# Layer norm 2 and the transposes to image layout move into the experts of layer 0

## The chip, the cores and the metric

One core of a Trainium2 chip runs the whole program. The metric is the device time of one execution in microseconds (us); a time that is quoted for a kernel is the median over its runs.

## What is computed

A block of depth two on an image of 128 channels and 48x48 pixels, which is also 2304 tokens of 128 channels. Each layer adds a mixer to its layer norm, then a mixture of experts. The parts near the change:

```python
t = _to_tokens(x)
t = t + _L0_ffn_ref(_ln_t(t), ...)        # out = tokens + sum_e combine_e * (gelu(tokens@w1_e + b1_e)@w2_e + b2_e)
x = _from_tokens(t, x)
x = x + _L1_conv_ref(_ln_c(x), ...)       # four depthwise 3x3 convolutions u, v, Dx, Dy, then 10 diffusion steps
t = _to_tokens(x)
t = t + _L1_ffn_ref(_ln_t(t), ...)

def _ln_c(v, eps=1e-06):
    m = jnp.mean(v, axis=1, keepdims=True)
    s = jnp.var(v, axis=1, keepdims=True)
    return (v - m) / jnp.sqrt(s + eps)
```

There are eight experts with the two best by the router's logits mixed (`combine`). Layer norm 2 is the `_ln_c` in front of `_L1_conv_ref`.

## The kernel before

Each engine has its program written out by hand, in order, with semaphores between them; an engine that waits holds everything behind the wait. `X` holds the tokens (18 tiles of 128 tokens by 128 channels), `XN` the normalised ones, `CT` a channel-major copy, `B[0]` to `B[7]` the eight PSUM banks. Six groups of three tiles (384 tokens, eight image rows) are used outside the experts, five groups of 460 or 462 tokens inside (`EDGES`).

**The experts** (`moe_pe`, `moe_act`, `moe_dve`, `moe_pool`, once for each layer `l`). A unit `u` is one expert for one token group, 40 units in all. PE computes the up product ten units ahead (`up`, as three products of high and low parts), ACT its gelu into `hg`, PE spreads the expert's gates over the partitions (`spread`, three units ahead), DVE multiplies the two (`gate`, into `hs`). For a split unit ACT casts `hs` to its high part (`high`, two units ahead), POOL or, for every fourth unit, DVE subtracts it to get the low part (`low`), and PE forms the down product from three products (`down`). For a whole unit (the first three and the last seven) `down` is one float32 product straight from `hs`. In unit 1 of the next group ACT copies the finished sum to `CT` (`evac`), in unit 2 PE transposes it back to tokens into bank 0 (`back`), and in unit 4 DVE adds it to `X` (`add_out`). In layer 0 DVE takes the statistics for layer norm 2 in unit 6 (`stat`).

PE's order in a unit, and the rule by which a spread waits for a gate three units earlier:

```python
def spread(u):
    if u >= LAG:
        pe.wait_ge(m["hs_ready"], u - LAG + 1)
...
for u in range(UNITS):
    if u + LAG < UNITS:
        spread(u + LAG)
    if u + AHEAD < UNITS:
        up(u + AHEAD)
    if u > E and u % E == 2:
        back(u // E - 1)
    down(u)
back(MG - 1)
```

**Between the experts of layer 0 and the convolutions.** DVE finishes layer norm 2 for all tokens at once (`norm(2)`: seven small operations, a square root on ACT with a table load ahead of it, a reciprocal), then two of three tiles of each group are normalised on DVE, one on ACT. PE transposes each group to image layout (`group_to_ch(2, g)`), with warm-up products (`keep_warm`) in front and between, which compute nothing. ACT copies each from PSUM three times: into the halves of `fstack` (the convolution's stacked operand, cast) and into `fpad` (`evac_ct`). DVE subtracts to get the low halves of `fstack` (`low_f`).

**The convolutions.** PE runs 288 products of 384 columns from `fstack` and `taps`. `uv(g)` gives u and v for group g into banks 4 to 7, and ACT takes them out in `uv_out(g)`. `dxy(g)` gives part of Dx and Dy into banks 0 to 3, and ACT takes them out in `xtaps_out(g)`; dxy(4) has to wait until xtaps_out(2) has freed its banks. DVE computes the other taps of Dx and Dy from `fpad` in `convolve`. In between ACT makes the force (`fdhi`), the first state (`hA`) and the high weights of layer 1 (`split_weights`), after loading the table of the sigmoid. Before, PE's order is uv(0), dxy(2), dxy(3), uv(1), dxy(4), and ACT's is force, state, weights, uv_out(0), xtaps_out(2), xtaps_out(3), uv_out(1). The first diffusion step waits for the last convolution.

Of the kernel before, what the change touches and what calls it, by code (L numbers as in the profile page):

```python
# [17 lines left out]
P = 128  # L18
# [33 lines left out]
SPLIT = 2  # L52


def program(nc, x_d, wq_d, wv_d, bqv_d, dft_d, syn_d, ident_d, identb_d, sel_d, rout_d, w_d, b1_d, b2_d, pick_d,
# [5 lines left out]
    with ctx:  # L61
# [50 lines left out]
        warm = sb("warm", [P, 16])  # L112

# [77 lines left out]
        pd_mul, pd_sum, pd_h = sem("pd_mul"), sem("pd_sum"), sem("pd_h")  # L191
        o_ready, otr_done, x3_ready = sem("o_ready"), sem("otr_done"), sem("x3_ready")
# [38 lines left out]
        def whole(u):  # L231
            return u < 3 or u >= UNITS - 7

        def on_dve(u):
            return not whole(u) and u % 4 == 3

        def on_pool(u):
            return not whole(u) and u % 4 != 3

        def rank(kind, u):  # L240
            return sum(kind(k) for k in range(u + 1))

        def split(u):
            return not whole(u)
# [45 lines left out]
        def _(pool):  # L290
# [4 lines left out]

            def residual(l):
                pool.wait_ge(ln_dve, G * (2 * l + 2))
                pool.wait_ge(ln_act, G * (2 * l + 2))
                for t in (slice(0, T // 2), slice(T // 2, T)):
                    nc.gpsimd.dma_start(flat(X[:, t, :]), flat(XN[:, t, :]), accum_op=ADD).then_inc(moe[l]["res_done"], 16)  # L300

            def moe_pool(l):
                m = moe[l]
                residual(l)
                for u in range(UNITS):
                    if on_pool(u):
                        w = width(u // E)
                        pool.wait_ge(m["hi_ready"], rank(split, u))
# [4 lines left out]
            nc.gpsimd.memset(ones[:, :], 1.0)  # L313
            for e in range(E):
# [75 lines left out]
        def _(act):  # L390
            loads = []

            def std(li):
                act.wait_ge(ln_var, li + 1)
# [11 lines left out]
            def evac_ct(li, g):  # L406
                act.wait_ge(tr_done, G * li + g + 1)
                b, src = g % 2, B[g % 2][:, 0:GN]
                if li == 2:
                    rows = slice(1 + GR * g, 1 + GR * (g + 1))  # L410
                    for h in range(2):
                        nc.scalar.copy(fstack[h][half(h), rows, 1:1 + W], bimg(b)[half(h)])
                    nc.scalar.copy(fpad[:, rows, 1:1 + W], bimg(b)).then_inc(ct_ready, 1)
                elif li == 0:
# [6 lines left out]
            def to_ch(li):  # L421
                act.wait_ge(ln_fac, li + 1)
# [6 lines left out]
            def split_weights(l):  # L429
# [3 lines left out]
                nc.scalar.copy(whi[:, :, :, :], wraw[:, :, :, :]).then_inc(whi_ready, 1)  # L433

# [894 lines left out]
```

## Time and profile before

| what | us |
|---|---|
| median of 3 runs | 438.64 |
| lowest, highest | 437.99, 440.38 |
| the profiled execution, its own time | 439.96 |
| span of the profiled execution | 438.2 |
| PE busy | 409.4 (93%) |
| DVE busy | 341.7 (78%) |
| ACT busy | 217.0 (50%) |
| POOL busy | 137.2 (31%) |

The span runs from the first to the last instruction of the profiled execution; its own time has the launch around it as well. Times in the rows count from the start of the span. PE's busy time counts matrix products whose ends are modelled, so that pipelined products overlap: the pace is read from the distance of their starts.

### The profile page before, as it was taken

What the parts mean: (1) busy time and instruction counts of PE and PEld (TensorE: products, weight loads), DVE (VectorE), ACT (ScalarE), POOL (GpSimd) and SP (SyncE); (2) the same over time, 40 slices, a digit from 0 to 9 for tenths busy, and PEclk for the clock granted to TensorE, in tenths of its full rate; (3) what the DMA queues carried; (4) which work ended last, traced back from release to release, by engine and by line L of the source; (5) the groups of instructions that cost most, each with busy time, mean ns of one, the idle gap of its engine ahead of it and who ended that gap; (6) DMA issues with size and microseconds to landing.
All of it is one profiled execution on the core that took longest, in us unless ns stands there. A gap on an engine that the chain in (4) does not pass through costs nothing.

```text
span 438.2 us, 5833 instructions
## 1 busy us (share of the span) xinstructions
PE 409.4 (93%) x2056; PEld 307.2 (70%) x2056; DVE 341.7 (78%) x592; ACT 217.0 (50%) x524; POOL 137.2 (31%) x147
## 2 busy tenths in 40 slices
PE   0799998999999999998999999999999998999996
PEld 0686886677766899997756666666666696677763
DVE  4954888554666999996999999999999788554553
ACT  1635158577652999662123322332223268577660
POOL 5608821255640000001133233323332501155550
PEclk9999999999999999999999999999999999999999
DMA  8500005000002000002577797777967605000001
GB/s 246 139 1 1 1 1 109 1 0 1 0 1 98 0 1 0 1 0 51 107 129 134 135 166 142 129 128 139 178 118 133 111 1 110 0 0 20 24 19 48
DMA packets 14415, 28.79 MB, mean 66 GB/s; under 512 B 1892, under 2 KB 6959, under 8 KB 14071
## 3 DMA queue, kind: packets, MB, share of 16 engines
q0 software_dynamic: 7776, 22.02, 27.7%
q1 hardware_dynamic: 6092, 6.24, 4.9%
q10 hardware_dynamic: 522, 0.21, 0.2%
q8 instruction: 15, 0.25, 0.2%
q14 instruction: 10, 0.08, 0.1%
HBM read 5.26 MB, written 1.18 MB: 15 GB/s over the span
## 4 chain that ended last, share of the span: by engine, by line
PE 73%; DVE 13%; ACT 7%; DMA 3%; issue 2%; POOL 1%; SPq 0%; ACTq 0%; DVEq 0%
PE B L1187 21%; PE B L1144 10%; PE B L961 6%; PE B L964 5%; PE B L966 5%; PE B L965 5%; PE B L1033 4%; DVE prod L909 3%; PE B L1011 3%; DMA prod<-prod 2%; PE B L1195 2%; PE B L1194 2%; PE B L976 2%; PE B L1079 1%; PE B L1050 1%
## 5 line engine op out<-in xcount | busy, mean ns | idle before, releaser
L1187 PE MATMUL B<-prod,ident 128*128 128x384 f32 x240 | 85.0, 492 | 2.1 <-DVE prod L909 1.8
L368 POOL DMA_DIRECT2D prod<-prod x40 | 33.9, 852 | 150.2 <-DVE prod L909 141.0
L309 POOL TENSOR_TENSOR hlo<-hs,hhi 128x460 fp32r<-128x460 f32 (+1 forms) x44 | 52.4, 1190 | 69.8 <-ACT hhi L456 69.8
L724 DVE TENSOR_TENSOR hs<-hg,B 128x460 f32<-128x460 f32 (+1 forms) x80 | 49.1, 631 | 26.7 <-PE B L1011 26.5
L450 ACT ACTIVATE hg<-B,b 128x460 f32<-128x460 f32 (+1 forms) x80 | 51.3, 645 | 32.6 <-PE B L966 28.6
L1187 PEld LDWEIGHTS B<-prod,ident 128*128 128x128 f32 x240 | 43.8, 189 | 33.2 <-DVE prod L909 8.2
L1144 PE MATMUL B<-fstack,taps 128*128 128x384 f32 x288 | 52.9, 344 | 0.0
L1144 PEld LDWEIGHTS B<-fstack,taps 128*128 128x128 f32 x288 | 52.0, 188 | 0.0
L909 DVE TENSOR_TENSOR prod<-hA,stepc 128x2304 f32<-128x2304 f32 (+1 forms) x20 | 42.5, 2156 | 4.9 <-issue 3.8
L961 PE MATMUL B<-ident 128*128 128x128 f32 x336 | 44.7, 286 | 0.9 <-POOL X L363 0.9
L909 DVE TENSOR_TENSOR prod<-hB,stepc 128x2304 f32<-128x2304 f32 (+1 forms) x20 | 42.5, 2156 | 1.5 <-ACT hB L585 0.7
L961 PEld LDWEIGHTS B<-ident 128*128 128x128 f32 x336 | 41.6, 200 | 2.0 <-POOL X L363 1.1
L964 PE MATMUL B<-chi,whi 128*128 128x460 f32 (+1 forms) x80 | 40.7, 509 | 0.8 <-ACT hg L450 0.3
L456 ACT CAST hhi<-hs 128x460 fp32r<-128x460 f32 (+1 forms) x60 | 34.0, 570 | 0.0
L966 PE MATMUL B<-chi,wlo 128*128 128x460 f32 (+1 forms) x80 | 29.8, 372 | 0.0
L965 PE MATMUL B<-clo,whi 128*128 128x460 f32 (+1 forms) x80 | 29.6, 370 | 0.0
L1011 PE MATMUL B<-combT,sel 72*128 72x460 bf16 (+1 forms) x80 | 28.8, 368 | 0.8 <-DVE hs L724 0.8
L579 ACT COPY hB<-B 128x8 f32<-128x8 f32 x30 | 5.2, 173 | 48.5 <-PE B L1187 48.3
L1187 PE MATMUL B<-XN,ident 128*128 128x384 f32 x80 | 29.1, 487 | 0.0
L976 PE MATMUL B<-ident,XN 128*128 128x128 f32 x72 | 14.0, 313 | 14.4 <-ACT XN L403 14.3
L1194 PE MATMUL B<-fdhi,identr 128*128 128x384 f32 x60 | 25.6, 427 | 0.0
L964 PE MATMUL B<-hhi,whi 128*128 128x460 f32 (+1 forms) x60 | 24.4, 407 | 0.5 <-POOL hlo L309 0.5
(188 smaller groups left out, 762.9 us busy)
## 6 DMA issues: line engine op xcount, KB each, us to landing
prod<-prod POOLq DMA_DIRECT2D x40, 384.0 KB, 4.4
XN<-XN POOLq DMA_DIRECT2D x10, 384.0 KB, 4.5
X<-XN POOLq DMA_DIRECT2D x4, 576.0 KB, 6.4
wraw<-w_in SPq DMA_DIRECT2D x2, 1024.0 KB, 9.1
X<-x_in SPq DMA_DIRECT2D x6, 192.0 KB, 5.2
dft<-dft_in SPq DMA_DIRECT2D x1, 850.5 KB
out<-X SPq DMA_DIRECT2D x3, 256.0 KB, 2.3
syn<-syn_in SPq DMA_DIRECT2D x1, 567.0 KB
```

Source lines behind the costliest of these rows:

```text
L309: nc.gpsimd.tensor_tensor(hlo[:, u % 4, 0:w], hs[:, u % 4, 0:w], hhi[:, u % 4, 0:w].bitcast(f32), SUB).then_inc(m["lo_pool"], 1)
L450: nc.scalar.activation(hg[:, u % AHEAD, 0:w], B[4 + u % 2][:, 0:w], ACT.Gelu, bias=b1[:, l, u % E:u % E + 1]).then_inc(m["gelu_done"], 1)
L724: tt(hs[:, u % 4, 0:w], hg[:, u % AHEAD, 0:w], sbank(u)[:, 0:w], MUL).then_inc(m["hs_ready"], 1)
L909: return tt(out, state, co, MUL)
L961: mmul(B[b][:, 0:P], ident[:, :], ident[:, :], start=True, stop=True)
L964: mmul(out, ahi, bhi, start=start, stop=False)
L965: mmul(out, ahi, blo, start=False, stop=False)
L966: return mmul(out, alo, bhi, start=False, stop=stop)
L1011: mmul(sbank(u)[:, 0:width(u // E)], sel[:, u % E, :], combT[:, mcol(u // E)], start=True, stop=True).then_inc(m["spread_done"], 1)
L1144: last = mmul(bimg(bank), taps[:, h, k, first + q, :], src, start=(q == 0 and k == 0), stop=(q == n - 1 and k == 1))
L1187: ins = mmul(B[g][:, 0:GN], ident[:, :], pslot(c, k)[:, h:h + GN], start=False, stop=last)
L1194: mmul(B[g][:, 0:GN], identr[:, :], fdhi[:, gcol(g)], start=True, stop=False)
```

## The change

Layer norm 2 is done group by group, with the experts' token groups, inside the experts of layer 0. For each of the first four groups, DVE adds the result in unit 3 of the next group (in both layers; before in unit 4), takes statistics in unit 4, the variance in unit 5 (`spread_of`) and the normalisation in unit 6 (`normal`); POOL raises the variance to the power -0.5 (`rstd`) in place of ACT's square root and DVE's reciprocal. After its down product in unit 7, PE transposes one image group (`to_state`), into bank 0; DVE copies it to `fpad` (`state_copy`) and ACT casts its halves to `fstack` (`state_halves`), both in unit 7. The last group is finished under the first convolutions. Units 5, 6 and 7 of groups 1 to 4 of layer 0 become whole, nine of which were split. The warm-up products and the table of the square root between experts and convolutions go; ACT takes uv_out(0) ahead of the force, and uv_out(1) ahead of xtaps_out(2); PE runs uv(1) ahead of dxy(2).

The diff, cut to its core:

```diff
+NTH = (0, 1, None, 2)
@@ helpers @@
-        def whole(u):
-            return u < 3 or u >= UNITS - 7
+        def whole(l, u):
+            return u < 3 or u >= UNITS - 7 or (l == 0 and u > E and u % E in (5, 6, 7))
@@ POOL @@
+            def rstd(g):
+                t = mtiles(g)
+                pool.wait_ge(ln2_var, g + 1)
+                nc.gpsimd.tensor_tensor(lnt[:, 7, t], lnt[:, 4, t], minus_half[:, 0:t.stop - t.start],
+                                        ALU.pow).then_inc(ln2_rstd, 1)
...
                 for u in range(UNITS):
-                    if on_pool(u):
+                    if l == 0 and u > E and u % E == 6:
+                        rstd(u // E - 1)
+                    if on_pool(l, u):
...
+                if l == 0:
+                    rstd(MG - 1)
@@ ACT @@
+            def state_halves(j):
+                act.wait_ge(fpd_ready, j + 1)
+                if j == 0:
+                    act.wait_ge(pads_done, 1)
+                rows = slice(1 + GR * j, 1 + GR * (j + 1))
+                for h in range(2):
+                    last = nc.scalar.copy(fstack[h][half(h), rows, 1:1 + W], bimg(j // 5)[half(h)])
+                last.then_inc(fst_ready, 1)
...
                     if u % E == 1 and u > E:
                         evac(u // E - 1)
+                    if l == 0 and u > E and u % E == 7:
+                        state_halves(u // E - 1)
                 evac(MG - 1)
+                if l == 0:
+                    state_halves(4)
+                    state_halves(5)
...
             moe_act(0)
-            load_table(ACT.Sqrt)
-            std(2)
-            act.wait_ge(pads_done, 1)
-            to_ch(2)
             load_table(ACT.Sigmoid)
-            act.wait_ge(ct_ready, 3 * G)
+            uv_out(0)
+            act.wait_ge(fpd_ready, G)
...
-            uv_out(0)
+            uv_out(1)
             xtaps_out(2)
             xtaps_out(3)
             dxy_out(0)
-            uv_out(1)
@@ DVE @@
+            def normal(g):
+                dve.wait_ge(dve_step, chain[0])
+                dve.wait_ge(ln2_rstd, g + 1)
+                for t in range(mtiles(g).start, mtiles(g).stop):
+                    last = ts(XN[:, t, :], X[:, t, :], lnt[:, 6, t:t + 1], lnt[:, 7, t:t + 1], SUB, MUL)
+                last.then_inc(ln2_x, 1)
+
+            def state_copy(j):
+                rows = slice(1 + GR * j, 1 + GR * (j + 1))
+                dve.wait_ge(ftr_done, j + 1)
+                nc.vector.tensor_copy(fpad[:, rows, 1:1 + W], bimg(j // 5)).then_inc(fpd_ready, 1)
...
                     gate(u)
-                    if u >= 1 and on_dve(u - 1):
+                    if u >= 1 and on_dve(l, u - 1):
                         low(u - 1)
-                    if u > E and u % E == 4:
+                    if u > E and u % E == 3:
                         add_out(u // E - 1)
-                    if u > E and u % E == 6 and l == 0:
-                        stat(u // E - 1)
+                    if l == 0 and u > E:
+                        if u % E == 4:
+                            stat(u // E - 1)
+                        if u % E == 5:
+                            spread_of(u // E - 1)
+                        if u % E == 6:
+                            normal(u // E - 1)
+                        if u % E == 7:
+                            state_copy(u // E - 1)
+                if l == 0:
+                    for j in range(3):
+                        low_f(j)
                 add_out(MG - 1)
                 if l == 0:
-                    link(stat(MG - 1))
+                    stat(MG - 1)
+                    spread_of(MG - 1)
+                    normal(MG - 1)
+                    low_f(3)
+                    state_copy(4)
+                    state_copy(5)
...
-            norm(2, 1e-6)
...
-            for g in range(3):
-                low_f(g)
-            convolve(0, 0, 1)
-            low_f(3)
-            convolve(0, 1, 2)
+            convolve(0, 0, 2)
             low_f(4)
             low_f(5)
@@ PE @@
+            def to_state(j):
+                pe.wait_ge(ln2_x, min(j + 1, MG))
+                for k in range(GT):
+                    last = tr(btile(j // 5, k), XN[:, GT * j + k, :], ident[:, :])
+                last.then_inc(ftr_done, 1)
...
                     down(u)
-                back(MG - 1)
+                    if l == 0 and u > E and u % E == 7:
+                        to_state(u // E - 1)
+                if l:
+                    back(l, MG - 1)
...
             moe_pe(0)
-            keep_warm(18)
-            for g in range(4):
-                group_to_ch(2, g)
-                keep_warm(3)
...
-            for r in range(3):
-                last = convolve(4, 0, 0, 0, TAPS, range(3 * r, 3 * r + 3))
-                if r < 2:
-                    group_to_ch(2, 4 + r)
-            last.then_inc(cpe_done, 1)
+            convolve(4, 0, 0, 0, TAPS, range(3))
+            back(0, MG - 1)
+            convolve(4, 0, 0, 0, TAPS, range(3, TAPS)).then_inc(cpe_done, 1)
             convolve(5, 0, 1, 0, TAPS).then_inc(cpe_done, 1)
-            pe.wait_ge(ct_ready, 3 * G)
+            to_state(4)
+            to_state(5)
+            uv(1)
+            pe.wait_ge(fst_ready, G)
+            pe.wait_ge(fpd_ready, G)
             dxy(2)
             dxy(3)
-            uv(1)
             dxy(4)
```

How the rows stand, at the places that the prediction speaks of. In brackets are the semaphores that a row waits for. First DVE in layer 0, before: gates 13 to 17 (the `hs` rows), with the statistics of group 0 and the subtraction of unit 15.

```order
L724 TENSOR_TENSOR hs<-hg,B7 128x462 [waits spread_done0,gelu_done0]
L724 TENSOR_TENSOR hs<-hg,B3 128x462 [waits spread_done0,gelu_done0]
L742 BN_STATS stats<-X 128x6 [waits x_out0]
L742 BN_STATS stats<-X 128x6 x2
L724 TENSOR_TENSOR hs<-hg,B6 128x462 [waits spread_done0,gelu_done0]
L724 TENSOR_TENSOR hs<-hg,B7 128x460 [waits spread_done0,gelu_done0]
L729 TENSOR_TENSOR hlo<-hs,hhi 128x462 [waits hi_ready0]
L724 TENSOR_TENSOR hs<-hg,B3 128x460 [waits spread_done0,gelu_done0]
```

The same place with the change, from gate 14 on.

```order
L777 TENSOR_TENSOR hs<-hg,B3 128x462 [waits spread_done0,gelu_done0]
L749 TENSOR_SCALAR XN<-X,lnt 128x128 [waits ln2_rstd,dve_step]
L749 TENSOR_SCALAR XN<-X,lnt 128x128 x2
L777 TENSOR_TENSOR hs<-hg,B6 128x462 [waits spread_done0,gelu_done0]
L755 COPY fpad<-B0 128x8x48 [waits ftr_done]
L777 TENSOR_TENSOR hs<-hg,B7 128x460 [waits spread_done0,gelu_done0]
L777 TENSOR_TENSOR hs<-hg,B3 128x460 [waits spread_done0,gelu_done0]
```

The normalisation now stands between gates 14 and 15, and the copy, which waits for PE's transposes, between gates 15 and 16. PE at that place with the change, from the spread of unit 18 to the down product of unit 16:

```order
L1084 MATMUL B6<-combT,sel 128x460 [waits hs_ready0]
L1018 MATMUL B5<-chi,whi 128x460 [waits gelu_done0]
L1019 MATMUL B5<-clo,whi 128x460
L1020 MATMUL B5<-chi,wlo 128x460
L1106 MATMUL B1<-hs,wraw 128x462 [waits hs_ready0]
L1075 MATMUL B0<-ident,XN 128x128 [waits ln2_x]
L1075 MATMUL B0<-ident,XN 128x128 x2
L1084 MATMUL B7<-combT,sel 128x460 [waits hs_ready0]
L1018 MATMUL B4<-chi,whi 128x460 [waits gelu_done0]
L1019 MATMUL B4<-clo,whi 128x460
L1020 MATMUL B4<-chi,wlo 128x460
L1018 MATMUL B2<-hhi,whi 128x460 [waits lo_pool0]
```

The down product of unit 15 is one whole product, and the transposes (L1075) stand between it and the spread of unit 19, which waits for gate 16. Next DVE where the second group's result is added, before:

```order
L724 TENSOR_TENSOR hs<-hg,B3 128x460 [waits spread_done0,gelu_done0]
L729 TENSOR_TENSOR hlo<-hs,hhi 128x460 [waits hi_ready0]
L737 TENSOR_TENSOR X<-X,B0 128x512 [waits acct_done0]
L724 TENSOR_TENSOR hs<-hg,B6 128x460 [waits spread_done0,gelu_done0]
L724 TENSOR_TENSOR hs<-hg,B7 128x460 [waits spread_done0,gelu_done0]
```

and with the change:

```order
L790 TENSOR_TENSOR X<-X,B0 128x512 [waits acct_done0]
L777 TENSOR_TENSOR hs<-hg,B3 128x460 [waits spread_done0,gelu_done0]
L782 TENSOR_TENSOR hlo<-hs,hhi 128x460 [waits hi_ready0]
L795 BN_STATS stats<-X 128x6 [waits x_out0]
L795 BN_STATS stats<-X 128x6 x3
```

The add (L737, now L790) stood behind gate 20 and the subtraction of unit 19; now it stands ahead of both.

## Rows read from the trace of the kernel before

**Rows 1.** Windows: busy us and count by engine, granted clock, DMA share, GB/s.

```profile
78.00:137.00 59.00, 57.59 (x260) 40.31 (x259) 33.98 (x66) 35.77 (x67) 26.19 (x22) 1.00 0.00 1
147.50:200.70 53.20, 53.20 (x300) 53.07 (x299) 48.88 (x60) 43.16 (x73) 0.00 (x0) 1.00 0.00 1
374.40:433.40 59.00, 57.63 (x260) 40.37 (x259) 31.43 (x52) 35.85 (x66) 26.18 (x22) 1.00 0.06 16
```

**Rows 2.** The chain of waits around the seam: start us, us, what.

```profile
133.87 3.10 PE B L1033 x8
...
147.77 1.09 PE B L1144 x6
```

**Rows 3.** Timeline of PE, start of layer 0's experts: the spreads of three units.

```profile
82.56 0.36 PE L1011 MATMUL B<-combT,sel 72*128 72x462 bf16 x1
...
84.16 0.36 PE L1011 MATMUL B<-combT,sel 72*128 72x462 bf16 x1
...
85.62 0.37 PE L1011 MATMUL B<-combT,sel 72*128 72x462 bf16 x1
```

**Rows 4.** Groups of layer 0's experts: busy us, mean ns, idle before, releasers.

```profile
L309 POOL TENSOR_TENSOR hlo<-hs,hhi 128x460 fp32r<-128x460 f32 x13 | 15.5, 1189 | 12.1 <-ACT hhi L456 12.1
L724 DVE TENSOR_TENSOR hs<-hg,B 128x460 f32<-128x460 f32 x24 | 14.8, 630 | 6.9 <-PE B L1011 6.8
...
L456 ACT CAST hhi<-hs 128x460 fp32r<-128x460 f32 x17 | 9.6, 569 | 0.0
```

**Rows 5.** Timeline of PE: three transposes and the product behind them.

```profile
121.46 0.55 PE L1050 MATMUL B<-ident,CT 128*128 128x128 f32 x3 [0.25 <-ACT CT L460]
121.77 0.46 PE L964 MATMUL B<-hhi,whi 128*128 128x460 f32 x1
```

**Rows 6.** Groups between 137 and 204 us: DVE's low halves, ACT's state halves.

```profile
L842 DVE TENSOR_TENSOR fstack<-fpad,fstack 64x384 fp32r<-64x384 f32 x12 | 6.7, 556 | 1.1 <-ACT fpad L413 0.9
L412 ACT CAST fstack<-B 64x384 fp32r<-64x384 f32 x12 | 5.7, 472 | 0.4 <-PE B L976 0.3
```

**Rows 7.** Timeline of PE near unit 31: a wait for POOL.

```profile
127.47 0.47 PE L964 MATMUL B<-hhi,whi 128*128 128x460 f32 x1 [0.23 <-POOL hlo L309]
```

**Rows 8.** Timeline of DVE: an add, then layer norm 2 after the experts.

```profile
96.53 0.55 DVE L737 TENSOR_TENSOR X<-X,B 128x384 f32<-128x384 f32 x1 [0.48 <-PE B L1050]
...
139.01 0.87 DVE L742 BATCH_NORM_STATS2 stats<-X 128x6 f32<-128x128 f32 x4
...
140.72 0.17 DVE L637 TENSOR_SCALAR lnt<-lnt 128x18 f32<-128x18 f32 x1
...
141.48 3.17 DVE L643 TENSOR_SCALAR XN<-X,lnt 128x128 f32<-128x128 f32 x12
```

**Rows 9.** POOL by line: ns min/median/max, first and last start us, forms.

```profile
L349 POOL TENSOR_TENSOR cstlo<-par,csthi x1: 301/301/301, 4.8 to 4.8; 128x56 fp32r<-128x56 f32 x1
...
L328 POOL TENSOR_SCALAR part<-partb,pick x4: 912/921/926, 17.9 to 44.2; 3x256 f32<-3x256 bf16 x2, 72x256 f32<-72x256 bf16 x2
...
L340 POOL TENSOR_TENSOR taps<-both,csthi x2: 3187/3190/3192, 5.2 to 14.3; 128x1792 fp32r<-128x1792 f32 x2
```

**Rows 10.** Timeline of PE: the convolution products.

```profile
150.35 50.27 PE L1144 MATMUL B<-fstack,taps 128*128 128x384 f32 x276
```

**Rows 11.** Timeline of ACT beside the convolutions.

```profile
152.62 1.28 ACT L399 ACT_TABLE_LOAD   x1
...
154.02 2.58 ACT L518 ACTIVATE fdhi<-fpad 128x384 fp32r<-128x384 f32 x6
...
160.96 2.75 ACT L534 ACTIVATE stepc<-B,bnt 64x384 f32<-64x384 f32 x4
163.73 0.47 ACT L542 COPY stepc<-B 64x384 f32<-64x384 f32 x1
```

**Rows 12.** Timeline of PE: warm-up records at the start and in the seam.

```profile
18.23 8.20 PE L961 MATMUL B<-ident 128*128 128x128 f32 x56
...
138.08 4.18 PE L961 MATMUL B<-ident 128*128 128x128 f32 x36
```

More of the change, by code:

```diff
@@ L229, in btile, with on_dve, on_pool, rank @@
             return B[b][:, P * k:P * (k + 1)]
-        def whole(u):
-            return u < 3 or u >= UNITS - 7
[L234 to L244, printed above, removed]
+        def whole(l, u):
+            return u < 3 or u >= UNITS - 7 or (l == 0 and u > E and u % E in (5, 6, 7))
+        def on_dve(l, u):
+            return not whole(l, u) and u % 4 == 3
+        def on_pool(l, u):
+            return not whole(l, u) and u % 4 != 3
+        def rank(kind, l, u):
+            return sum(kind(l, k) for k in range(u + 1))
+        def split(l, u):
+            return not whole(l, u)
         def mcol(g):
@@ L406, in evac_ct @@
             def evac_ct(li, g):
[L407 to L414, printed above, removed]
+                act.wait_ge(tr_done, G * NTH[li] + g + 1)
+                src = B[g % 2][:, 0:GN]
+                if li == 0:
                     nc.scalar.activation(absx[:, gcol(g)], src, ACT.Abs)
@@ L473, in moe_act @@
                         gelu(u + AHEAD)
[L474 removed]
+                    if u + SPLIT < UNITS and split(l, u + SPLIT):
                         high(u + SPLIT)
@@ L527, in _ @@
             split_weights(1)
-            def uv_out(g):
-                for h in range(2):
-                    k = 2 * g + h
-                    act.wait_ge(cpe_done, k + 1)
-                    for j, buf in enumerate((a_xp, a_ym)):
-                        last = nc.scalar.activation(buf[half(h), gcol(g)], B[4 + k % 4][half(j), 0:GN], ACT.Relu,
-                                                    bias=bbi[half(j), h:h + 1], scale=bsc[half(j), h:h + 1])
-                    last.then_inc(uv_ready, 1)
             def xtaps_out(g):
@@ L1003, in comb_pe, with back @@
                     last.then_inc(combT_done, 1)
+            def back(l, g):
+                m = moe[l]
+                pe.wait_ge(m["acc_ready"], g + 1)
+                if g:
+                    pe.wait_ge(m["x_out"], g)
+                if l == 0 and g >= 2:
+                    pe.wait_ge(fst_ready, g - 1)
+                    pe.wait_ge(fpd_ready, g - 1)
+                t = mtiles(g)
+                for k in range(t.start, t.stop):
+                    last = tr(btile(0, k - t.start), CT[:, P * k:P * (k + 1)], ident[:, :])
+                last.then_inc(m["acct_done"], 1)
+            def to_state(j):
[3 more added lines that the diff above has]
+                last.then_inc(ftr_done, 1)
             def moe_pe(l):
```

82 lines of the change are left out of this document (49 added, 33 removed).

## The prediction

> **What bounds the kernel now.** I began with the table of windows, because it says which engine is full in which stage. In both expert stages PE is busy for 57.6 of 59.0 us, and from 147.5 us to the first diffusion step for all of 53.2 us, at a granted clock of 1.00, where DVE is busy for 48.9 [rows 1]. The only seam between the two is 137.0 to 147.5 us. The chain of waits shows it: the last eight records of the down products end at 136.97, the first convolution starts at 147.77 [rows 2], and 36 warm-up records in between, 4.18 us of PE [rows 12], compute nothing. So PE sets the pace on both sides of the seam, and 10.6 us in it belong to layer norm 2. Anything that moves into the experts must fit beside a full PE; the next reading is therefore PE's own beat there, and the durations on the engines that feed it.
>
> PE's beat is one unit (an expert of a token group). With a split down product it is 1.46 us (84.16 to 85.62), with a whole one 1.60 us (82.56 to 84.16) [rows 3]. Seven products in 1.46 us are 0.21 us each: spread 0.21, up 0.62, down 0.63. A gate takes DVE 0.63 us, the cast of its result ACT 0.57, the subtraction POOL 1.19 [rows 4].
>
> **The change, part by part.** *Nine more whole units* in layer 0: 9 x 0.14 = +1.3 us on PE. *Transposes to image layout*, three sets inside the experts, 0.31 us each by the three transposes whose next product starts 0.31 us later [rows 5]: +0.9 us. (A fourth set is in the tail below.)
>
> *The copy's round trip.* DVE's copy of a state group stands ahead of gate 16 (and 24, 32) and waits for PE's transposes, which stand behind down 15 (23, 31). PE's next product, the spread of unit u+3, waits for that same gate. So PE stands from its transposes on: their flight 0.24 us (0.55 less 0.31 [rows 5]), the copy, the gate 0.63 [rows 4], some 0.03 us of hand-over. The copy isn't in the trace on DVE. ACT's half-height cast of this width, out of PSUM, takes 0.47, DVE's half-height subtraction 0.56 [rows 6]. I take 0.55, as the nearer engine. Sum 1.45 us, three times: +4.4 us.
>
> *The first split unit behind it.* Unit 16 needs its gate's result cast and subtracted before its down product: 0.57 + 1.19 + two hand-overs of 0.05 = 1.86 us, while PE has spread, up and the bias product for 1.05 us. It stands 0.8 us; so does unit 24; unit 32 has no up left and stands 1.45 us. +3.1 us. Units 29 to 31 no longer need POOL, which takes back a stand of 0.2 us there [rows 7].
>
> *The residual add one unit earlier*, in both layers. It now stands ahead of gate 12 and of the subtraction of unit 11, and waits for the transposes that PE runs in unit 10. From their start: flight 0.55 [rows 5], add 0.55 [rows 8], gate 0.63, subtraction as long as the gate, together some 2.4 us; PE has 0.31 + 0.63 + 0.21 + 0.62 = 1.8 us of work. PE stands 0.6 us, in three groups: +1.8 us in layer 0, and +1.8 us in layer 1, which gets nothing for it.
>
> *The last group of layer 0.* From unit 30 on there are no up products, and a whole unit is down to 0.98 us (two of the eight records that took 3.10 us [rows 2], and a spread). Behind the transposes of group 3 DVE has the add 0.6, statistics 0.87, seven small operations 1.0 (139.88 to 140.89), four normalisations 1.1 (12 took 3.17) [rows 8], and four gates of 0.6: 6.0 us. PE has 4.25 us up to its last down product. +1.8 us. Sum for the experts of layer 0: 1.3 + 0.9 + 4.4 + 3.1 - 0.2 + 1.8 + 1.8 = +13.1 us.
>
> *POOL's power* isn't in the trace. It hardly costs less than 0.30 us, a subtraction on 56 columns; far above it stands 0.92 us, an operation with a factor on 256 columns [rows 9]. For three or four columns I take 0.35. In the groups it is hidden: from PE's transposes in unit 10 DVE is through gate 15 after 6.4 us (flight, add, four gates, subtraction, statistics, small operations, three normalisations), and PE asks for it after 7.7 (0.31 + 0.63 + 2.06 + 1.46 + 2 x 1.60). In the last group 30 convolution products cover it. At 0.92 it adds 0.6 at most. On POOL the first operation of a large form took no longer than the second, 3187 to 3192 ns for both [rows 9]. The Trainium skill (GPSIMD Engine Reference, Instruction dispatch) speaks against the change here: the first call of a freshly loaded GpSimd kernel pays a code load of about 6 us without a row of its own. By the row the sum stays as it is; by that rule, if a power counts as such a kernel, it would be an estimated 4.5 us larger, once.
>
> *The tail.* Before, from the last down product, 136.97, to the end of the convolutions, 200.62: 63.65 us. 276 of the products take 50.27 us, 0.182 each [rows 10]. After the change, counted from the last down product: transposes 0.31, flight 0.24, copy 0.55, then the low halves of groups 0 and 1 (four of about 0.5 [rows 6]) before the first product may start, at 3.05 us. So 7.5 us of the seam go. Then 288 products, 52.4 us, and the last group's transposes with two more sets to image layout, 1.1 us. But ACT gets a queue in front of the copies that free PE's banks for dxy(4). It starts the last two state halves at 11.2 us (the transposes at 10.66, flight, copy), ends them at 13.1 (four casts of 0.47 [rows 6]); then table load and warm-up 1.4 (152.62 to 154.02), uv_out(0) 2.75, forces, state and weights 6.94 (154.02 to 160.96), uv_out(1) 2.75, and the four copies of xtaps_out(2), 0.47 each [rows 11]: 28.9 us. PE reaches dxy(4) 68 products after 10.66 us, at 23.1, and stands 5.8 us. Before, xtaps_out(2) stood ahead of uv_out(1) and uv(1) ran in that place. The tail takes 3.05 + 52.4 + 1.1 + 5.8 = 62.3 us: -1.35 us.
>
> **Sum:** 13.1 - 1.35 + 1.8 = +13.55 us. The profiled execution took 439.96 us for a span of 438.2, so this one would take 453.5; it lies 1.3 us above the median of the three runs shown, 438.64, and against that median the forecast is **452.2 us**.
>
> **The rivals.** *The clock drops.* The stand of 5.8 us at dxy(4), with the warm-up products gone from this stage, may cost PE its higher level. At the start, after PE had stood for its input, 56 warm-up records took 8.20 us; 36 in the seam took 4.18 [rows 12], which makes 6.5 for 56: one return from 1.2 to 2.4 GHz costs 1.7 us. Time 453.9, or 455.6 if it falls in the 2.7 us before the first convolution too. Against it: none of the stages of rows 1 reads below 1.00. The Trainium skill (TensorE: Matmul & The Clock Gate, Part 1) has an idle PE fall back to half clock; no row here shows it for such a stand.
>
> *The waits cost nothing* (the other side). If DVE's lead of up to three gates swallowed the round trips, and ACT were ready at dxy(4), only 1.3 + 0.9 - 0.2 us would be added and 7.1 us go: 433.5 us. This is decided where PE reaches the spread of unit 19: faster if gate 16 is done by then. For it: before, the add waited for transposes too, and stood beside a full PE. Against it: that wait had two units of PE between it and the transposes; this gate stands behind a copy that needs the unit just ended.
>
> *Only ACT's queue is shorter* than its rows, and dxy(4) doesn't stand: 446.4 us. For it: the stand is the difference of two long sums; against it, the rows carry no waits.
>
> *The power is slow.* Beyond some 1.6 us (0.35 and the 1.3 to spare) it stands in front of gates 15, 23 and 31; in the last group all of it counts, in the tail what goes beyond 1.5. At 2 us: 3 x 0.35 + 1.65 + 0.5 = 3.2, 455.4 us; at 3 us 460. For it: a power is more than an add.
>
> **How the numbers follow.** Forecast 0.47, clock 0.29, power 0.09, ACT's queue 0.09, no cost 0.06. The range 446 to 456 takes in the first two, ACT's queue and the bounds of the copy (0.47: -0.3 us in all) and of the power (+0.6), and leaves out the last case and most of the slow power. A change under 0.5%, about 2.2 us, can't be told from none here. Faster 0.05, same 0.03 (most of the stands hidden), slower 0.92.
>
> **What would show it.** PE waiting some 1.4 us for a gate after each of the first three sets of image transposes, then for POOL; layer 1's experts at 60.8 instead of 59.0 us; the first convolution 3 us after the last down product; one stand of nearly 6 us before dxy(4), released by ACT. It is wrong if the experts of layer 0 take under 66 us, or the time comes out under 446.

## The result and the profile after

The changed kernel took **458.77 us** (median of 4 runs, 457.69 to 464.47) beside 438.44 us for the kernel before (4 runs): a ratio of 1.0472, 95% interval 1.0436 to 1.0508, which is slower by 20.3 us. The forecast was 452.2 us, with a range of 446 to 456. The direction was right; the time lies above the range. The profiled execution took 458.55 us for a span of 456.7. One run further down, of split_again at 462.86 us, fell into a slower state of the chip and is left out of its figures.

The stages of both traces, in us. The experts run from the first spread to the end of the last down product, the convolutions from the start of the first to the end of the last; "diffusion" runs from its first product on DVE to layer 1's first spread.

| stage | before | after | difference | forecast |
|---|---|---|---|---|
| experts of layer 0 | 59.0 | 72.0 | +13.0 | +13.1 |
| last down product to first convolution | 10.6 | 3.4 | -7.2 | -7.5 |
| convolutions | 53.1 | 64.2 | +11.1 | +6.2 |
| diffusion | 173.7 | 173.3 | -0.4 | 0 |
| experts of layer 1 | 59.0 | 60.7 | +1.7 | +1.8 |

Four of five stages came within 0.4 us. The missing 5 us lie in the convolutions. The windows of the kernel after show what they are made of (columns as in [rows 1]; the third from the end is the granted clock):

```profile
78.30:150.30 72.00, 62.17 (x262) 40.10 (x262) 39.16 (x108) 34.33 (x63) 22.70 (x20) 1.00 0.00 1
150.30:153.70 3.40, 0.35 (x5) 0.14 (x2) 2.90 (x6) 1.50 (x3) 0.00 (x0) 0.83 0.67 229
153.70:159.40 5.70, 5.70 (x19) 5.60 (x20) 3.34 (x14) 0.00 (x0) 0.07 (x1) 0.50 0.13 50
159.40:176.40 17.00, 16.99 (x96) 16.62 (x95) 14.68 (x23) 11.85 (x22) 0.94 (x1) 1.00 0.00 0
176.40:182.40 6.00, 0.00 (x0) 0.00 (x0) 6.00 (x8) 5.84 (x9) 0.00 (x0) 0.79 0.00 0
182.40:186.70 4.30, 4.27 (x13) 4.27 (x14) 3.23 (x4) 4.21 (x7) 0.00 (x0) 0.50 0.02 4
186.70:217.90 31.20, 31.20 (x174) 31.19 (x174) 26.07 (x32) 18.29 (x28) 0.00 (x0) 1.00 0.00 1
391.30:452.00 60.70, 58.28 (x260) 40.16 (x259) 30.65 (x52) 36.15 (x66) 26.11 (x22) 1.00 0.05 16
```

In two stretches PE is busy all the time and gets through products at about half the pace: 13 in the 4.3 us from 182.4, where the 17.0 us from 159.4 hold 96, most of them in both of the same 384 columns. The granted clock there is 0.50, the lower of its two levels (1.2 of 2.4 GHz); everywhere else in these products it is 1.00. Each stretch stands behind a window in which PE did nearly nothing. Before the change the whole stage read 1.00 [rows 1].

The timeline of PE after the change shows the stands (the bracket is the idle time before a row and who ended it):

```profile
105.54 0.49 PE L1075 MATMUL B<-ident,XN 128*128 128x128 f32 x3
107.22 0.37 PE L1084 MATMUL B<-combT,sel 72*128 72x460 bf16 x1 [1.19 <-DVE hs L777]
...
109.10 0.48 PE L1018 MATMUL B<-hhi,whi 128*128 128x460 f32 x1 [0.68 <-POOL hlo L321]
...
138.73 0.37 PE L1084 MATMUL B<-combT,sel 72*128 72x460 bf16 x1 [1.19 <-DVE hs L777]
...
140.57 0.48 PE L1018 MATMUL B<-hhi,whi 128*128 128x460 f32 x1 [1.28 <-POOL hlo L321]
...
149.27 1.04 PE L1106 MATMUL B<-hs,wraw 128*128 128x460 f32 x2 [1.20 <-DVE hs L777]
150.15 0.49 PE L1075 MATMUL B<-ident,XN 128*128 128x128 f32 x3
153.69 2.26 PE L1206 MATMUL B<-fstack,taps 128*128 128x384 f32 x6 [3.05 <-DVE fstack L762]
...
182.43 1.01 PE L1206 MATMUL B<-fstack,taps 128*128 128x384 f32 x2 [6.04 <-ACT XN L563]
```

After the image transposes (L1075) PE waits for a gate (L777), then for POOL's subtraction (L321); before the convolutions for DVE's low halves (L762); before dxy(4) for ACT's copies (L563). These are the places and the releasers that the forecast named. Six convolution products take 2.26 us here; in the kernel before 276 of them took 0.182 us each [rows 10]. The chain of waits of the kernel after (start us, us, what) shows the stand before them, a copy and then the four subtractions, the first and the last of which stand here:

```profile
150.31 0.34 PE B L1075 x3
...
150.67 0.57 DVE fpad L755
151.24 0.02 issue
151.26 0.55 DVE fstack L762
...
152.99 0.57 DVE fstack L762
153.55 0.14 issue
153.69 2.26 PE B L1206 x6
```

POOL's power, by line (ns min/median/max, first and last start us, forms; then who waited for it):

```profile
L303 POOL TENSOR_TENSOR lnt<-lnt,minus_half x5: 851/1007/1018, 100.5 to 159.3; 128x4 f32<-128x4 f32 x3, 128x3 f32<-128x3 f32 x2
...
who waited for it (us, times):
  DVE XN L749: 3.2, 5
```

### The profile page after: what moved, and what is told of

Same layout as the page of the kernel before. It is cut to its first block, busy times and chain, and to the rows that moved or that the text cites. A ratio compares the mean times of both kernels' runs of the same rounds, so it can differ in the third digit from the quotient of the medians.

```text
span 456.7 us, 5712 instructions
## 1 busy us (share of the span) xinstructions
PE 411.1 (90%) x1987; PEld 303.8 (67%) x1987; DVE 345.2 (76%) x627; ACT 206.7 (45%) x500; POOL 134.9 (30%) x147
## 4 chain that ended last, share of the span: by engine, by line
PE 66%; DVE 15%; ACT 10%; issue 4%; DMA 2%; POOL 1%; SPq 0%; DVEq 0%; ACTq 0%
PE B L1250 21%; PE B L1206 8%; PE B L1015 5%; PE B L1018 5%; PE B L1106 4%; PE B L1020 4%; PE B L1019 4%; DVE prod L963 4%; PE B L1084 3%; PE B L1258 2%; PE B L1257 2%; ACT stepc L540 1%; PE B L1146 1%; PE B L1069 1%; PE B L1030 1%
## 5 line engine op out<-in xcount | busy, mean ns | idle before, releaser
L321 POOL TENSOR_TENSOR hlo<-hs,hhi 128x460 fp32r<-128x460 f32 (+1 forms) x38 | 45.0, 1191 | 84.7 <-ACT hhi L475 84.7
L1206 PE MATMUL B<-fstack,taps 128*128 128x384 f32 x288 | 57.2, 362 | 9.1 <-ACT XN L563 6.0
L1206 PEld LDWEIGHTS B<-fstack,taps 128*128 128x128 f32 x288 | 55.9, 202 | 9.6 <-ACT XN L563 6.4
L777 DVE TENSOR_TENSOR hs<-hg,B 128x460 f32<-128x460 f32 (+1 forms) x80 | 48.4, 628 | 13.3 <-PE B L1084 13.3
L1015 PE MATMUL B<-ident 128*128 128x128 f32 x276 | 37.6, 291 | 0.9 <-POOL X L378 0.9
L475 ACT CAST hhi<-hs 128x460 fp32r<-128x460 f32 (+1 forms) x51 | 29.1, 572 | 17.7 <-DVE hs L777 17.7
L1015 PEld LDWEIGHTS B<-ident 128*128 128x128 f32 x276 | 35.0, 204 | 2.0 <-POOL X L378 1.1
L790 DVE TENSOR_TENSOR X<-X,B 128x512 f32<-128x512 f32 (+1 forms) x10 | 6.3, 634 | 34.6 <-PE B L1069 34.6
L1106 PE MATMUL B<-hs,wraw 128*128 128x460 f32 (+1 forms) x58 | 26.9, 554 | 1.5 <-DVE hs L777 1.5
L1018 PE MATMUL B<-hhi,whi 128*128 128x460 f32 (+1 forms) x51 | 21.4, 420 | 4.9 <-POOL hlo L321 2.8
```

The costliest lines, as they stand in the source:

```text
L777: tt(hs[:, u % 4, 0:w], hg[:, u % AHEAD, 0:w], sbank(u)[:, 0:w], MUL).then_inc(m["hs_ready"], 1)
L1015: mmul(B[b][:, 0:P], ident[:, :], ident[:, :], start=True, stop=True)
L1018: mmul(out, ahi, bhi, start=start, stop=False)
L1106: last = mmul(acc, wraw[:, 1, e, :], hs[:, u % 4, 0:w], start=False, stop=e == E - 1)
L1206: last = mmul(bimg(bank), taps[:, h, k, first + q, :], src, start=(q == 0 and k == 0), stop=(q == n - 1 and k == 1))
```

## The experiments

The theory after the result: the mechanisms of the forecast hold, and the 5 us that it lacked are two falls of TensorE's clock, brought on by the stands before the first convolution and before dxy(4). The rivals: the products behind the stands are slow for another reason (at 150.3 us the weights of layer 1 arrive, 229 GB/s in the window above), or the stands have other causes than the queues named. Times are medians of 3 to 5 runs. Ratios are against the kernel before on the same chip; as the chips differ by up to 1 us, they are the better comparison between two experiments.

### Filling the stands with warm-up products (warm_both, warm_fit, warm_second)

```
+            keep_warm(24)
             convolve(4, 0, 0, 0, TAPS, range(3))
...
             dxy(3)
+            pe.wait_ge(uv_ready, 2)
+            keep_warm(46, 4)
             dxy(4)
```

> The changed kernel with 24 warm-up products in PE's stand before the first convolution and 46 in its stand before dxy(4), nothing else moved. Theory (the two stands cost TensorE its higher level, and the products behind them at the lower one make up the 5 us that the forecast lacked): the granted clock reads 1.00 through the convolutions, their stage takes about 59.3 us instead of 64.2, and the time is about 454 us instead of 458.8. Rival (the products behind the stands are slow for another reason, such as the weight transfer of layer 1 that runs at that moment): the stage stays within 1 us of 64.2 and the time at 458 to 459.

Measured: 461.13 us, ratio 1.0515 (1.0470 to 1.0561). The time went up, against both expectations, by a mistake in the dose: one call makes two records of 0.11 us each, so 48 records filled 5.3 us where PE had stood for 3.05, and 92 records 10.2 us where it had stood for 6.04. The windows over the convolutions read:

```profile
150.20:155.64 5.44, 5.44 (x51) 5.44 (x50) 3.89 (x7) 1.50 (x3) 0.00 (x0) 1.00 0.59 196
155.64:161.00 5.36, 5.36 (x34) 5.32 (x33) 2.36 (x12) 0.00 (x0) 1.01 (x1) 1.00 0.00 0
...
187.00:219.50 32.50, 32.50 (x182) 32.50 (x181) 25.21 (x31) 18.63 (x28) 0.00 (x0) 1.00 0.00 1
```

The clock stays at 1.00, and the first products behind the stand run at full pace: 34 records in 5.36 us, against 19 in 5.70. The weight transfer runs beside the warm-up products here (196 GB/s) and is over when the first convolution starts, so this kernel alone doesn't rule it out. The stage without its warm-up products is 63.85 - 10.2 = 53.7 us; in the changed kernel, without its stand, it is 64.2 - 6.0 = 58.2. The next two kernels have a smaller dose, for both stands (12 and 26 calls) and for the second alone (26).

> As warm_both, with 12 and 26 warm-up products, which at 0.22 us each fill 2.6 of the first stand and 5.7 us of the second instead of overrunning both. Theory (the clock costs 4.9 us): granted clock 1.00 through the convolutions, their stage 59.3 us, the first one still 3.4 us behind the last down product, time about 454. Rival (the overrun of warm_both hid something else, and the stands cost nothing at the clock): stage 63 to 64 us, time 458.

> The changed kernel with 26 warm-up products in the stand before dxy(4) alone. Theory (each stand brings its own fall of the clock): the first fall stays, the second goes, the convolutions take about 62 us, against 64.2 without warm-up products and 59.9 with both stands filled. Rival (one fall brings the other): 60 us or less, or 64.

Measured for both stands filled: 455.23 us, ratio 1.0388 (1.0331 to 1.0445), convolutions 59.87 us. For the second alone: 456.96 us, ratio 1.0410 (1.0385 to 1.0435), convolutions 62.42 us. Windows of the first of the two kernels:

```profile
148.80:153.90 5.10, 4.05 (x29) 3.42 (x29) 3.55 (x8) 1.49 (x3) 0.00 (x0) 1.00 0.40 129
153.90:171.00 17.10, 16.99 (x97) 16.91 (x98) 14.87 (x35) 8.60 (x17) 1.01 (x1) 1.00 0.06 25
...
139.50:143.50 4.00, 4.00 (x12) 2.29 (x13) 0.00 (x0) 0.00 (x0) 0.00 (x0) 0.57 0.00 0
```

and of the second:

```profile
153.40:159.30 5.90, 5.85 (x20) 5.79 (x21) 3.40 (x14) 0.00 (x0) 0.21 (x1) 0.51 0.14 57
...
182.00:215.90 33.90, 33.63 (x186) 33.64 (x187) 29.41 (x36) 22.80 (x35) 0.00 (x0) 1.00 0.00 1
```

Products that compute nothing, put where PE would have stood, make the convolutions shorter. From 64.20 to 62.42 and 59.87 us: the second fall costs 1.8 us, the first 2.5, together **4.3 us**. Each stand brings its own. The whole kernel gets faster too (1.0388 and 1.0410 for 1.0472), but its intervals touch or overlap, so the price is read from the stage.

The weight transfer is out as the cause. With both stands filled, it still runs when the convolutions start, and the first six products take 1.36 us at a clock of 1.00, where they took 2.26 in the changed kernel (and in the second stretch of the changed kernel only 4 GB/s flow):

```profile
154.01 1.36 PE L1206 MATMUL B<-fstack,taps 128*128 128x384 f32 x6 [0.29 <-DVE fstack L762]
```

```profile
154.00:155.00 1.00, 0.99 (x5) 0.99 (x6) 0.99 (x2) 0.00 (x0) 0.00 (x0) 1.00 0.82 336
```

The last row of the windows above shows a third fall, in the experts, behind the stands of 1.19 and 1.29 us of group 3; the last group takes 13.04 us there instead of 11.38 (from the bias product to the last down). The profiled execution of the changed kernel has none at that place, nor has that of warm_both; six profiled kernels with these stands have one (warm_fit, warm_second, scalar_order, low_early, add4_layer1, power_product). The time of warm_fit came out 1.2 us above the expectation; as its profiled execution, with the third fall, was the fastest of the four at 454.51 us, that fall alone doesn't explain it.

### The kernel before without the warm-up products of its seam (before_cold)

```
-            keep_warm(18)
             for g in range(4):
                 group_to_ch(2, g)
-                keep_warm(3)
```

> The kernel before without the 30 warm-up products of its seam between the experts of layer 0 and the convolutions. Theory (those products, idle work, kept the clock for the convolutions, and the change removed them with the seam): the clock falls in the seam, the first convolutions run at half pace, and the time is 2 to 4 us above the kernel before, 440.5 to 442.5. Rival (the transposes of the seam hold the clock by themselves): no difference above 0.7 us.

Measured: 441.34 us, ratio 1.0064 (1.0042 to 1.0086). Windows of the seam and the first convolutions:

```profile
139.50:146.60 7.10, 3.07 (x12) 2.14 (x12) 6.08 (x21) 5.46 (x13) 0.00 (x0) 0.51 0.07 30
146.60:149.80 3.20, 3.20 (x12) 3.05 (x12) 2.57 (x5) 2.79 (x8) 0.00 (x0) 0.50 0.02 5
```

As the theory expected: the fall starts in the seam and reaches 3.2 us into the convolutions. The 30 calls that compute nothing (60 records, 36 of them in the row of [rows 12]) were worth 2.5 us by the medians; in the two profiled executions, seam and convolutions together took 65.3 us for 63.7. The reading that no stage of [rows 1] falls below 1.00 was true of stages whose one stand had been filled.

### ScalarE's queue (scalar_order)

```
-            for dst, src in ((win(hA, 0, H, 0, 0), win(fpad, 0, H, 0, 0)),
...
-                last = nc.scalar.copy(dst, src)
-            last.then_inc(pd_h, G)
-            split_weights(1)
...
-            uv_out(1)
             xtaps_out(2)
             xtaps_out(3)
+            for dst, src in ((win(hA, 0, H, 0, 0), win(fpad, 0, H, 0, 0)),
...
+                last = nc.scalar.copy(dst, src)
+            last.then_inc(pd_h, G)
+            split_weights(1)
+            uv_out(1)
             dxy_out(0)
```

> The changed kernel with ScalarE's copies xtaps_out(2) and xtaps_out(3) set ahead of the copies of the state, the weights and uv_out(1). Theory (the stand before dxy(4) is ScalarE's queue alone, and the second fall of the clock comes from it): the stand of 6.0 us and about 2.1 us of products at half pace go, the convolutions take about 56 us and the time is about 450.7. Rival (what is put behind is late next, at the first diffusion step or at uv(3)): some 4 us of it come back and the time is 454 to 456.

Measured: 452.40 us, ratio 1.0303 (1.0272 to 1.0335). The stand before dxy(4) and the second fall are gone, and the convolutions take 54.9 us. Some of it comes back at the first diffusion step, the place that the rival named, but by DVE, which is busy for 50.05 of the 51.5 us before: DVE's first product of the step starts 1.7 us behind the last convolution instead of 0.1, and PE stands there for 3.17 us, with a mean clock of 0.72 in the 12 us around it. With the late start and this fall the diffusion takes 3.2 us more than in the changed kernel. PE's timeline at that place:

```profile
215.66 1.65 PE L1249 MATMUL B<-prod,ident 128*128 128x384 f32 x2 [3.17 <-DVE prod L962]
```

The theory is right on the cause; on the time it was 1.7 us too hopeful. The profiled execution also has the fall in the experts described above.

### The copy one unit later (copy_later)

```
                     gate(u)
+                    if l == 0 and u >= 2 * E and u % E == 0:
+                        state_copy(u // E - 2)
...
-                        if u % E == 7:
-                            state_copy(u // E - 1)
```

> The changed kernel with VectorE's copy of a state group (and ScalarE's halves) one unit later, behind gate 16, 24 and 32 instead of ahead of it, the last one behind the loop. Theory (the three stands of 1.2 us in front of a spread are the round trip of that copy): no such stand is left, those in front of the first split unit stay at 0.6 to 0.8, layer 0's experts take 67.5 to 68.5 us instead of 72.0, time 454.5. Rival (VectorE's own load in those units sets the pace): the stands move to the next units, the experts stay over 71 us and the time over 457.5.

Measured: 452.91 us, ratio 1.0308 (1.0284 to 1.0331), experts 67.1 us. Timeline of PE, the image transposes and the rows behind them:

```profile
104.29 0.49 PE L1078 MATMUL B<-ident,XN 128*128 128x128 f32 x3
104.61 0.36 PE L1087 MATMUL B<-combT,sel 72*128 72x460 bf16 x1
...
107.84 0.47 PE L1021 MATMUL B<-hhi,whi 128*128 128x460 f32 x1 [0.56 <-POOL hlo L321]
```

The spread follows its transposes after 0.32 us instead of 1.68; POOL's stand of unit 16 moves to unit 17 and is 0.1 us shorter. The round trip of the copy is shown, and the experts gain 4.9 us.

### The low halves inside the experts (low_early)

```
+                        if u in (18, 26):
+                            low_f(u // E - 2)
...
-                    for j in range(3):
-                        low_f(j)
+                    low_f(2)
```

> The changed kernel with the low halves of groups 0 and 1 at units 18 and 26 inside the experts. Theory (PE's stand before the first convolution is made by these four subtractions, and the first fall of the clock by the stand): the first convolution starts about 0.7 us behind the last down product instead of 3.4, the clock falls once, before dxy(4), and the time is about 454 (2.7 us of stand and 2.8 of slow products, less about 1.1 for a wait that then shows behind the first six products). Rival (the subtractions cost as much in the experts, where a gate waits for each): the experts grow by 2 us and the time is 456 or more.

Measured: 455.90 us, ratio 1.0378 (1.0351 to 1.0405). The first convolution starts 0.1 us behind the last down product, and its fall is gone. Yet the convolutions take 63.7 us, and the experts (from the first bias product) 72.5 instead of 70.0. Windows:

```profile
140.50:144.00 3.50, 3.50 (x9) 1.79 (x9) 0.00 (x0) 0.00 (x0) 0.00 (x0) 0.52 0.00 0
...
173.20:179.30 6.10, 0.08 (x1) 0.00 (x0) 6.10 (x8) 5.94 (x10) 0.00 (x0) 0.91 0.00 0
179.30:185.40 6.10, 6.08 (x20) 6.08 (x21) 5.02 (x6) 4.79 (x8) 0.00 (x0) 0.53 0.01 3
```

Two falls again. One lies in the experts and costs 1.65 us (last group 13.03 us instead of 11.38), with 0.8 us more of waits in two groups. The other is that before dxy(4); it now begins late in the stand, so that PE has 6.1 us of products at a mean of 0.53 instead of 4.3 us at 0.50. What a fall costs depends on where the low stretch begins. The stand before the first convolution is explained; it shrinks by 3.3 us, of which a wait of 1.13 us behind the first six products takes some back, as expected. The rival's figures came out (experts 2.5 us longer, time 455.9), but its cause holds for the 0.8 us alone: the rest is a fall that five kernels without these subtractions show too.

### The add, the power and the whole units (add4_layer1, power_product, split_again)

```
-                    if u > E and u % E == 3:
+                    if u > E and u % E == (4 if l else 3):
                         add_out(u // E - 1)
```

> The changed kernel with the residual add of layer 1 back behind gate 4 of each group; layer 0 keeps it behind gate 3. Theory: layer 1's experts return from 60.7 to 59.0 us, nothing else changes, time about 457.1. Rival (the growth of layer 1 has another cause): they stay at 60.7 and the time at 458.8.

Measured: 457.28 us, ratio 1.0406 (1.0362 to 1.0450). Layer 1's experts fit in 58.9 us; this window takes the place of the 60.7 us above:

```profile
391.80:450.70 58.90, 57.50 (x260) 40.34 (x259) 31.42 (x52) 35.78 (x66) 26.16 (x22) 1.00 0.06 16
```

The earlier add alone costs layer 1 its 1.8 us.

```
-                nc.gpsimd.tensor_tensor(lnt[:, 7, t], lnt[:, 4, t], minus_half[:, 0:t.stop - t.start],
-                                        ALU.pow).then_inc(ln2_rstd, 1)
+                nc.gpsimd.tensor_tensor(lnt[:, 7, t], minus_half[:, 0:t.stop - t.start],
+                                        minus_half[:, 0:t.stop - t.start], MUL).then_inc(ln2_rstd, 1)
...
-            nc.gpsimd.memset(minus_half[:, :], -0.5)
+            nc.gpsimd.memset(minus_half[:, :], -0.01)
```

> The changed kernel with a product of two constants in place of POOL's power (the reciprocal standard deviation of layer norm 2 is left out). Theory (the power, 1.02 us, is hidden in every group and in the tail, as the forecast said of values up to 0.92): the experts of layer 0 and the convolutions keep their lengths within 0.4 us, time 458 to 459. Rival (VectorE's wait of 0.64 us for each power reaches PE through the gate behind it): the experts shrink by 0.6 us in each of three groups or more, time under 457.

Measured: 457.40 us, ratio 1.0436 (1.0365 to 1.0507), which can't be told from 1.0472. The line of the product, and PE's row before the last image transposes:

```profile
L303 POOL TENSOR_TENSOR lnt<-minus_half x5: 194/200/203, 98.8 to 158.6; 128x4 f32<-128x4 f32 x3, 128x3 f32<-128x3 f32 x2
```

```profile
148.57 1.04 PE L1106 MATMUL B<-hs,wraw 128*128 128x460 f32 x2 [0.54 <-DVE hs L777]
```

This kernel leaves out the reciprocal standard deviation. The three earlier groups keep their lengths within 0.02 us, so there the power is hidden. In the last group it isn't: the stand is 0.54 us instead of 1.20. (The group itself takes 12.36 us for 11.38, as this execution has the fall in the experts; the kernels with that fall and the power take 13.0.) The expectation called the power hidden there too, and was wrong by 0.66 us.

```
-            return u < 3 or u >= UNITS - 7 or (l == 0 and u > E and u % E in (5, 6, 7))
+            return u < 3 or u >= UNITS - 7
```

> copy_later with the nine additional whole units split again as before the change. Theory (a whole unit costs PE 0.14 us more than a split one): 9 x 0.14 less about 0.2 for POOL is 1.1 us less than copy_later, 451.8. Rival (the power stands on POOL in front of unit 14's subtraction, and VectorE's row is too full for unit 15's, so that split units there wait): 1 us or more above copy_later, 454 or more.

Measured: 457.63 us, ratio 1.0408 (1.0346 to 1.0471), where copy_later has 1.0308: some 4.4 us more. The rival held. PE's timeline at units 30 and 31:

```profile
136.65 0.48 PE L1021 MATMUL B<-hhi,whi 128*128 128x460 f32 x1 [1.30 <-POOL hlo L321]
...
138.81 0.48 PE L1021 MATMUL B<-hhi,whi 128*128 128x460 f32 x1 [0.91 <-DVE hlo L784]
```

The groups take 15.47, 17.03 and 15.72 us instead of 14.08, 15.28 and 13.13. The nine whole units cost 1.3 us on PE's own beat, and even so these groups are 5.7 us shorter with them: split, they wait for POOL and DVE.

### All steps later (all_later)

If each stand is an order in which a step comes too soon behind what it waits for, later places should do without them. The transposes to image layout go into the accumulator bank that is idle from the second unit of a group on, so that bank 0 is free for the residual.

```
+SB = (1, 2, 1, 2, 0, 1)
...
-                    if u > E and u % E == 3:
+                    if u > E and u % E == 4:
                         add_out(u // E - 1)
+                    if l == 0 and u % E == 5 and u >= E + 5:
+                        stat((u - 5) // E - 1)
...
+                    if l == 0 and u % E == 6 and u >= E + 14:
+                        state_copy((u - 14) // E - 1)
...
-                    if l == 0 and u > E and u % E == 7:
-                        to_state(u // E - 1)
+                    if l == 0 and u % E == 2 and u >= E + 10:
+                        to_state((u - 10) // E - 1)
```

> The changed kernel with each step one or more units later: the add of both layers behind gate 4, statistics, spread and normalisation behind gates 5, 6 and 7, the transposes to image layout behind down product 18, 26 and 34 into the idle one of the two accumulator banks, the copies behind gate 22, 30 and 38, the low halves of groups 0 to 2 at units 26, 34 and 39, and ScalarE's order of scalar_order. Theory (each of the stands is an order in which a copy stands too close behind what it waits for): no stand above 0.5 us is left in the experts, before the first convolution or before dxy(4), the granted clock is 1.00, layer 0's experts take about 61.5 us, the convolutions 55, and with up to 2 us given back at the first diffusion step the time is 432 to 435, under the kernel before. Rival (VectorE has no room beside PE for this work, wherever it stands): the stands come back in other units, the experts take 65 us or more, and the time is over 438.

Measured: **432.68 us**, ratio **0.9856** (0.9832 to 0.9879), 1.4% faster than the kernel before. Windows of layer 0's experts, the convolutions and the two after them:

```profile
78.40:137.40 59.00, 58.24 (x257) 40.32 (x256) 41.02 (x111) 33.55 (x62) 22.84 (x20) 1.00 0.00 1
136.80:191.00 54.20, 54.20 (x305) 53.91 (x304) 52.51 (x79) 40.42 (x65) 1.01 (x1) 1.00 0.06 20
...
192.80:196.80 4.00, 1.83 (x12) 1.51 (x10) 4.00 (x3) 1.15 (x2) 0.91 (x1) 1.00 0.00 0
197.00:200.60 3.60, 2.71 (x4) 1.51 (x5) 3.60 (x3) 0.00 (x0) 1.62 (x2) 0.55 0.91 175
```

PE is full through both stages at 1.00: the experts take 60.6 us, the convolutions 54.2 with no seam in front, and no stand above 0.3 us is left in either once the first units are through. The same work that makes the kernel 20 us slower in one order makes it 6 us faster in another. What is left is DVE: it is busy for 52.5 of 54.2 us in the convolutions, and its first product of the diffusion starts 1.8 us behind the last of them; there PE waits, and the clock falls once (the last row). The rival, that DVE has no room beside PE, holds at this last place only. What each of the moves gives by itself was tried only for those of the sections above.

## Why the forecast missed

**The step that failed is the tail's: "288 products, 52.4 us", at 0.182 each throughout.** From the last down product to the end of the convolutions it gave 62.3 us; it took 67.6. Of the 5.3 us more, 4.3 are the two falls of the clock, measured by filling their stands. 0.6 are the two stands themselves (3.4 and 6.0 us for 3.05 and 5.8); 0.4 isn't assigned.

The clock was a rival at 0.29, with the right two places, and with 455.6 us for both falls; at the price that was measured it would have been 456.5. Two things were wrong with it. The chance rested on the sentence that no stage of [rows 1] reads below 1.00; but the stand between those stages was filled with warm-up products, and the kernel before without them falls too. The price, 1.7 us a fall, was that of one return under the warm-up products of the start [rows 12]; here the falls cost 2.5 and 1.8 us, and some 2.5 can be reckoned for that of low_early (20 records in 6.1 us, where 20 x 0.182 is 3.6). The Trainium skill (TensorE: Matmul & The Clock Gate, Part 1) has an idle PE fall back to half clock; by that rule the time comes out higher than the forecast, and the trace agrees, with 0.50 behind stands of 3.05 and 6.04 us.

**The experts of layer 0** came to +13.0 us for +13.1. The round trip was 1.19 us behind the modelled end of the transposes, 1.68 from their start to the spread, for 1.45 + 0.31 = 1.76. The first split unit stood 0.68, 0.65 and 1.28 us for 0.8, 0.8 and 1.45. So close a sum is in part luck: up to the last group the experts took 9.3 us more, for 9.8 by the forecast's terms, and the last group 3.7 for 3.25, where the power, put at nothing, showed with 0.66. The add's 1.8 us was shown in layer 1 alone; in layer 0 its share was not tried by itself.

**The power** took 1.01 us, above the upper bound of 0.92. Hidden in three groups, as forecast; in the last one 0.66 us shows, close to the 0.6 that the forecast allowed for 0.92. The first of the five powers starts at 100.52 us, 0.1 us behind the DVE row that releases it, and takes 0.89 us; DVE waits 0.46 us for it. The Trainium skill (GPSIMD Engine Reference, Instruction dispatch) has the first call of a freshly loaded kernel pay a load of about 6 us without a row of its own; these rows leave no room for one.

**The stand before dxy(4)** was forecast at 5.8 us from ACT's queue and was 6.04, released by ACT. Both of its ends came some 3 us later than reckoned (PE there 26.1 us behind the last down product for 23.1, ACT done after 32.1 for 28.9), as the first fall lies ahead of both; the difference stayed. **Layer 1** took +1.7 for +1.8.

**The base.** The sum was made on an execution that lay 1.3 us above its median, and that was taken off. The profiled execution of the changed kernel, 458.55 us, lies 0.2 us from its median, so the 1.3 us were not there to be taken off. Why stays open: eight executions of the kernel before, beside those of before_cold, lie between 438.37 and 440.05 us at mean clocks of 0.998 to 1.000, so a difference of this size needs no fall of the clock. The runs of the changed kernel do differ in their mean clock, 0.985, 0.984, 0.981 and 0.970 at 458.55, 457.69, 459.0 and 464.47 us.

The figures add up: 452.2 + 5.3 (tail) + 1.3 (base) - 0.2 (experts) - 0.1 (diffusion, with the first spread 0.3 us later) = 458.5, for a median of 458.77.

## What to carry to other kernels

Where the granted clock falls behind a stand of TensorE, price it as the stand plus the products at half pace behind it, and read a profile without falls with care: look for filler products in its stands before concluding that stands are harmless. Work moved beside a full engine is best placed a unit or more behind what it waits for, on every queue it passes: right behind their source the copy stood PE still for 1.19 us a time (4.9 us in all with what followed) and the add cost layer 1's groups 0.5 to 0.7 us each; one unit later neither did. Where a change moves the time by far more than the work it adds, try the same work in other places of the order before giving it up.

## What was not expected of the hardware

- Warm-up products in a stand made a stage shorter by 1.8 and 2.5 us; warm-up products removed from the kernel before made it slower by 2.5 us by the medians.
- The price of a fall depends on what PE has to do in the low stretch: behind nearly the same stand of 6.0 us it ran 4.3 us of products at 0.50 in one kernel, and 6.1 at 0.53 in another. In the experts two stands of 1.2 and 1.3 us were followed by a fall in some profiled executions, and not in others.
- POOL's power with 3 or 4 columns takes 0.85 and 1.0 us, five times as long as its product of the same form (0.20 us).
